# Where the cyclic program of four engines jumps back: another first step, the same cyclic order

### What is the reference?

```python
    x = _layernorm(x + _L0_gnn_ref(x, adj, ...), axis=-1)        # steps with number 0 and 1
    x = _layernorm(x + _L1_gnn_ref(x, adj, adj[None], ...), axis=-1)   # number 2, 8 heads
    x = _layernorm(x + _L2_gnn_ref(x, adj, L2_gnn_W, L2_gnn_a), axis=-1)   # number 3, 4 heads
    x = _layernorm(x + _L3_gnn_ref(x, adj, L3_gnn_W, L3_gnn_a), axis=-1)   # number 4, 4 heads

def _L2_gnn_ref(x, adj, W, a):
    Wh = jnp.einsum('bnf,hfd->bhnd', x, W)
    e = ei[:, :, :, None] + ej[:, :, None, :]        # ei, ej: Wh times the halves of a
    e = jnp.where(e > 0, e, ALPHA * e)
    e = jnp.where(adj[None, None] > 0, e, MASK_VAL)
    att = jax.nn.softmax(e, axis=-1)
    h = jnp.einsum('bhij,bhjd->bhid', att, Wh)
    return jax.nn.elu(h.transpose(0, 2, 1, 3).reshape(B, N, H * hs))
```

### What was edited?

The lists of SyncE, TensorE, VectorE and ScalarE are rotated: the same steps follow one another in the same cyclic order, but another step is first, and a step that comes to stand before the jump instead of after it, or after it instead of before, has its `~` changed by one. GpSimd's list is only wrapped differently. The jump back moves

- on SyncE from between `fw.3` and `f1.3.0` to between `f1.1.0` and `fw.4`
- on TensorE from between `h.1.1` and `score.3` to between `heads.2.7.1` and `wide_out.0.2`
- on VectorE from between `rows.3.0` and `rows.3.1` to between `norm.4` and `score.3.0`
- on ScalarE from between `rows.3` and `h.1.0` to between `step.2.6` and `elu.4.0`

```diff
 SCHEDULE = {
     "sync": """
-        ~~f1.3.0 ~~f1.3.1 ~~f1.3.2 ~~f1.3.3 ~fw.1 ~f1.1.0 ~~fw.4 ~~f1.4.0 ~~f1.4.1
-        ~~f1.4.2 ~fw.2 ~~f1.4.3 ~f1.2.0 fw.0 ~f1.2.1 ~f1.2.2 f1.0.0 ~f1.2.3 ~f1.2.4 ~f1.2.5 ~f1.2.6 ~f1.2.7
-        ~fw.3""",
+        ~~fw.4 ~~f1.4.0 ~~f1.4.1 ~~f1.4.2 ~fw.2 ~~f1.4.3 ~f1.2.0 fw.0 ~f1.2.1 ~f1.2.2 f1.0.0 ~f1.2.3 ~f1.2.4
+        ~f1.2.5 ~f1.2.6 ~f1.2.7 ~fw.3 ~f1.3.0 ~f1.3.1 ~f1.3.2 ~f1.3.3 fw.1 f1.1.0""",
     "tensor": """
-        ~~score.3 ~h.1.2 ~h.1.3 ~rows.1 ~~heads.3.0.0 ~~heads.3.1.0 ~score.1 ~~heads_n.3.0.0 ~~heads.3.2.0
...
-        ~heads.2.4.1 wide_out.0.1 ~skip.1 ~heads.2.6.0 ~heads.2.5.1 ~heads.2.6.1 ~heads.2.7.0 ~heads.2.7.1
-        wide_out.0.2 wide_out.0.3 ~oT skip.3 ~wout.0 ~wout.1 mlp2.0 mlp2.1 ~xT.3 ~h.3.0 ~h.3.1 ~h.3.2 ~h.3.3
-        ~rows.3 h.1.0 h.1.1""",
+        ~wide_out.0.2 ~wide_out.0.3 ~~oT ~skip.3 ~~wout.0 ~~wout.1 ~mlp2.0 ~mlp2.1 ~~xT.3 ~~h.3.0 ~~h.3.1
...
+        ~heads.2.6.0 ~heads.2.5.1 ~heads.2.6.1 ~heads.2.7.0 ~heads.2.7.1""",
     "vector": """
-        ~~rows.3.1 ~~score.3.1 ~~score.3.2 ~~products.3.0 ~~products.3.1 ~~rest1.3.0 ~~T.3.0 ~~rest1.3.1
...
+        ~~score.3.0 ~~rows.3.0 ~~rows.3.1 ~~score.3.1 ~~score.3.2 ~~products.3.0 ~~products.3.1 ~~rest1.3.0
...
         ~residual2.1 fold.3.1 ~stats.2.1 ~stats.2.2 ~stats.2.3 ~norm.2 ~~stats.4.1 ~~stats.4.2 ~~stats.4.3
-        ~~norm.4 ~score.3.0 ~rows.3.0""",
+        ~~norm.4""",
     "scalar": """
-        ~h.1.0 ~h.1.1 ~~exps.3 ~h.1.2 ~h.1.3 ~~step.3.0 ~~step.3.1 ~rows.1 ~~step.3.2 ~~step.3.3 ~exps.1
...
-        ~all_v.0 ~all_v.1 ~step.2.4 ~all_v.2 ~all_v.3 ~step.2.5 ~step.2.6 ~~elu.4.0 ~step.2.7 ~~elu.4.1
-        elu.0.0 elu.0.1 elu.0.2 ~oT elu.0.3 mlp2.0 ~xT.3 ~h.3.0 ~h.3.1 mlp2.1 ~h.3.2 ~h.3.3 ~rows.3""",
+        ~~~elu.4.0 ~~step.2.7 ~~~elu.4.1 ~elu.0.0 ~elu.0.1 ~elu.0.2 ~~oT ~elu.0.3 ~mlp2.0 ~~xT.3 ~~h.3.0
+        ~~h.3.1 ~mlp2.1 ~~h.3.2 ~~h.3.3 ~~rows.3 ~h.1.0 ~h.1.1 ~~exps.3 ~h.1.2 ~h.1.3 ~~step.3.0 ~~step.3.1
...
+        ~~step.4.0 ~~step.4.1 ~rows.2 h.0.0 ~~step.4.2 ~exps.2 h.0.1 h.0.2 h.0.3 rows.0 ~~step.4.3 ~step.2.0
+        ~step.2.1 ~step.2.2 exps.0 ~step.2.3 ~all_v.0 ~all_v.1 ~step.2.4 ~all_v.2 ~all_v.3 ~step.2.5 ~step.2.6""",
...
```

More of the change, by code:

```diff
@@ L50 @@
-        wide_out.0.2 wide_out.0.3 ~oT skip.3 ~wout.0 ~wout.1 mlp2.0 mlp2.1 ~xT.3 ~h.3.0 ~h.3.1 ~h.3.2 ~h.3.3
-        ~rows.3 h.1.0 h.1.1""",
+        ~wide_out.0.2 ~wide_out.0.3 ~~oT ~skip.3 ~~wout.0 ~~wout.1 ~mlp2.0 ~mlp2.1 ~~xT.3 ~~h.3.0 ~~h.3.1
+        ~~h.3.2 ~~h.3.3 ~~rows.3 ~h.1.0 ~h.1.1 ~~score.3 ~h.1.2 ~h.1.3 ~rows.1 ~~heads.3.0.0 ~~heads.3.1.0
+        ~score.1 ~~heads_n.3.0.0 ~~heads.3.2.0 ~~heads_n.3.0.1 ~~heads_n.3.1.0 ~~heads_n.3.1.1 ~~heads.3.0.1
+        ~~heads.3.1.1 ~~heads_n.3.2.0 ~~heads.3.3.0 ~~heads_n.3.2.1 ~~heads.3.2.1 ~~heads.3.3.1
@@ new lines @@
+        ~~heads_n.3.3.0 ~~heads_n.3.3.1 ~~skip.0 xT.0 ~res.0 ~wide_out.1.0 ~res.1 ~wide_out.1.1 ~wide_out.1.2
+        ~wide_out.1.3 mlp1.0 mlp1.1 mlp1.2 mlp1.3 ~~xT.4 ~~h.4.0 ~~h.4.1 ~~h.4.2 ~~h.4.3 ~xT.2 ~skip.2
+        ~~rows.4 ~h.2.0 ~h.2.1 ~h.2.2 ~~score.4 ~h.2.3 h.0.0 ~rows.2 h.0.1 h.0.2 ~score.2 h.0.3
+        ~~heads_n.4.0.0 rows.0 ~~heads.4.0.0 ~~heads_n.4.0.1 ~~heads.4.1.0 ~~heads.4.0.1 ~~heads_n.4.1.0
+        ~~heads.4.1.1 ~~heads.4.2.0 ~~heads.4.2.1 ~~heads_n.4.1.1 ~~heads_n.4.2.0 ~~heads.4.3.0
@@ L52 @@
+        ~~heads_n.4.2.1 ~~heads.4.3.1 score.0 ~all_v.0 ~all_v.1 ~~heads_n.4.3.0 ~~~skip.4 ~~heads_n.4.3.1
+        ~heads.2.0.0 ~heads.2.0.1 ~heads.2.1.0 ~all_v.2 ~all_v.3 ~heads.2.2.0 ~heads.2.1.1 ~heads.2.2.1
+        ~heads.2.3.0 den wide_out.0.0 ~heads.2.3.1 ~heads.2.4.0 ~heads.2.5.0 ~heads.2.4.1 wide_out.0.1 ~skip.1
+        ~heads.2.6.0 ~heads.2.5.1 ~heads.2.6.1 ~heads.2.7.0 ~heads.2.7.1""",
     "vector": """
-        ~~rows.3.1 ~~score.3.1 ~~score.3.2 ~~products.3.0 ~~products.3.1 ~~rest1.3.0 ~~T.3.0 ~~rest1.3.1
@@ L54 @@
-        ~~T.3.1 ~rows.1.0 ~~N.3.0 ~rows.1.1 ~~T.3.2 ~score.1.0 ~~N.3.1 ~~T.3.3 ~score.1.1 ~~N.3.2
-        ~~combine.3.0.0 ~~N.3.3 ~wide_weights.1.0 ~~combine.3.0.1 ~wide_weights.1.1 ~~combine.3.1.0
+        ~~score.3.0 ~~rows.3.0 ~~rows.3.1 ~~score.3.1 ~~score.3.2 ~~products.3.0 ~~products.3.1 ~~rest1.3.0
+        ~~T.3.0 ~~rest1.3.1 ~~T.3.1 ~rows.1.0 ~~N.3.0 ~rows.1.1 ~~T.3.2 ~score.1.0 ~~N.3.1 ~~T.3.3 ~score.1.1
+        ~~N.3.2 ~~combine.3.0.0 ~~N.3.3 ~wide_weights.1.0 ~~combine.3.0.1 ~wide_weights.1.1 ~~combine.3.1.0
@@ L74 @@
         ~residual2.1 fold.3.1 ~stats.2.1 ~stats.2.2 ~stats.2.3 ~norm.2 ~~stats.4.1 ~~stats.4.2 ~~stats.4.3
-        ~~norm.4 ~score.3.0 ~rows.3.0""",
+        ~~norm.4""",
     "scalar": """
-        ~h.1.0 ~h.1.1 ~~exps.3 ~h.1.2 ~h.1.3 ~~step.3.0 ~~step.3.1 ~rows.1 ~~step.3.2 ~~step.3.3 ~exps.1
-        ~~elu.3.0 ~~elu.3.1 xT.0 ~elu.1.0 ~elu.1.1 mlp1.0 mlp1.1 ~~xT.4 ~~h.4.0 mlp1.2 ~~h.4.1 ~~h.4.2 mlp1.3
-        ~~h.4.3 ~xT.2 ~~rows.4 ~h.2.0 ~~exps.4 ~h.2.1 ~h.2.2 ~h.2.3 ~~step.4.0 ~~step.4.1 ~rows.2 h.0.0
-        ~~step.4.2 ~exps.2 h.0.1 h.0.2 h.0.3 rows.0 ~~step.4.3 ~step.2.0 ~step.2.1 ~step.2.2 exps.0 ~step.2.3
-        ~all_v.0 ~all_v.1 ~step.2.4 ~all_v.2 ~all_v.3 ~step.2.5 ~step.2.6 ~~elu.4.0 ~step.2.7 ~~elu.4.1
-        elu.0.0 elu.0.1 elu.0.2 ~oT elu.0.3 mlp2.0 ~xT.3 ~h.3.0 ~h.3.1 mlp2.1 ~h.3.2 ~h.3.3 ~rows.3""",
+        ~~~elu.4.0 ~~step.2.7 ~~~elu.4.1 ~elu.0.0 ~elu.0.1 ~elu.0.2 ~~oT ~elu.0.3 ~mlp2.0 ~~xT.3 ~~h.3.0
+        ~~h.3.1 ~mlp2.1 ~~h.3.2 ~~h.3.3 ~~rows.3 ~h.1.0 ~h.1.1 ~~exps.3 ~h.1.2 ~h.1.3 ~~step.3.0 ~~step.3.1
+        ~rows.1 ~~step.3.2 ~~step.3.3 ~exps.1 ~~elu.3.0 ~~elu.3.1 xT.0 ~elu.1.0 ~elu.1.1 mlp1.0 mlp1.1 ~~xT.4
+        ~~h.4.0 mlp1.2 ~~h.4.1 ~~h.4.2 mlp1.3 ~~h.4.3 ~xT.2 ~~rows.4 ~h.2.0 ~~exps.4 ~h.2.1 ~h.2.2 ~h.2.3
+        ~~step.4.0 ~~step.4.1 ~rows.2 h.0.0 ~~step.4.2 ~exps.2 h.0.1 h.0.2 h.0.3 rows.0 ~~step.4.3 ~step.2.0
+        ~step.2.1 ~step.2.2 exps.0 ~step.2.3 ~all_v.0 ~all_v.1 ~step.2.4 ~all_v.2 ~all_v.3 ~step.2.5 ~step.2.6""",
     "gpsimd": """
-        load_x ~~rest2.3.0 ~~rest2.3.1 ~~rest2.3.2 ~~rest2.3.3 ~~~store_y ~~rstd.3 ~rstd.1 ~~rest2.4.0 ~~rest2.4.1
-        ~~rest2.4.2 ~~rest2.4.3 ~rest2.2.0 ~rest2.2.1 ~rest2.2.2 ~rest2.2.3 pT_sum.0 pT_sum.1 pT_sum.2 ~rstd.2
-        load_res ~~rstd.4""",
+        load_x ~~rest2.3.0 ~~rest2.3.1 ~~rest2.3.2 ~~rest2.3.3 ~~~store_y ~~rstd.3 ~rstd.1 ~~rest2.4.0
+        ~~rest2.4.1 ~~rest2.4.2 ~~rest2.4.3 ~rest2.2.0 ~rest2.2.1 ~rest2.2.2 ~rest2.2.3 pT_sum.0 pT_sum.1
+        pT_sum.2 ~rstd.2 load_res ~~rstd.4""",
 }
```

### What did one profiled run look like?

One profiled execution on the slowest core, in us unless ns is written; L12 is line 12 of the kernel. 1 busy time (PEld: TensorE's weight loads), 2 busy tenths in 40 slices (PEclk: granted clock), 3 DMA queues, 4 the chain that ended last, 5 costly groups with the idle time before them and its releaser, 6 DMA issues.

```text
span 4506.0 us, 125858 instructions
## 1 busy us (share of the span) xinstructions
PE 4033.0 (90%) x48676; PEld 3126.9 (69%) x48676; DVE 3726.4 (83%) x7308; ACT 2593.2 (58%) x4935; POOL 1002.5 (22%) x716
## 2 busy tenths in 40 slices
PE   6899998999999999999999999999999998999974
PEld 4677766777767677767677667777667777676763
DVE  5689888888888888888888888888888888888986
ACT  2566655656555656555665555665556565556552
POOL 0122212222212222212222112222122222122221
PEclk8999999999999999999999999999999999999987
DMA  2111111111111111111111111111111111111110
GB/s 73 43 42 49 58 40 46 58 42 49 53 44 47 54 41 54 50 42 51 49 42 58 43 43 58 46 45 56 42 47 58 41 49 53 44 47 53 40 48 29
DMA packets 108343, 217.11 MB, mean 48 GB/s; under 512 B 17824, under 2 KB 19616, under 8 KB 107744
## 3 DMA queue, kind: packets, MB, share of 16 engines
q1 hardware_dynamic: 93120, 158.25, 11.1%
q0 software_dynamic: 13824, 50.34, 3.3%
q10 hardware_dynamic: 800, 0.00, 0.0%
HBM read 190.58 MB, written 17.96 MB: 46 GB/s over the span
## 4 chain that ended last, share of the span: by engine, by line
PE 56%; DVE 20%; issue 12%; ACT 7%; DMA 4%; DVEq 1%; ACTq 0%; POOL 0%; SPq 0%; POOLq 0%
PE bank L1122 31%; PE bank L1203 16%; DVE tm L844 5%; ACT tm L1056 3%; PE bank L1114 3%; PE bank L1248 3%; DVE nm L850 2%; DMA f_rows<-f_dram 2%; DVE regionB L830 2%; PE bank L1231 2%; DVE zbA L741 2%; DVE regionC L837 2%; DVE regionA L732 1%; DVE qB L876 1%; ACT rows L1008 1%
## 5 line engine op out<-in xcount | busy, mean ns | idle before, releaser
L1056 ACT ACTIVATE tm<-f_rows,steep 128x512 bf16<-128x512 f32 x2048 | 1287.7, 709 | 84.7 <-PE bank L1203 47.7
L1203 PE MATMUL bank<-regionC,tm 128*128 128x65 bf16 x12288 | 493.1, 203 | 178.1 <-DVE regionC L837 152.7
L596 POOL TENSOR_TENSOR regionC<-regionC 128x520 bf16<-128x520 f32 x256 | 390.2, 1543 | 956.2 <-DVE regionC L837 956.2
L1203 PEld LDWEIGHTS bank<-regionC,tm 128*128 128x128 bf16 x12288 | 462.1, 104 | 193.3 <-issue 189.0
L590 POOL TENSOR_TENSOR rstd<-ve,minus_half 128x4 f32<-128x4 f32 x128 | 142.5, 1113 | 2006.3 <-DVE ve L809 2006.3
L1203 PE MATMUL bank<-regionC,nm 128*128 128x65 bf16 x12288 | 464.9, 197 | 45.9 <-DVE nm L850 45.7
L1203 PEld LDWEIGHTS bank<-regionC,nm 128*128 128x128 bf16 x12288 | 429.6, 99 | 57.4 <-issue 30.6
L1122 PE MATMUL bank<-wx,regionA 128*128 128x256 f32 (+1 forms) x2048 | 462.5, 381 | 2.1 <-DVE wx L632 2.1
L1122 PE MATMUL bank<-regionA 128*128 128x512 f32 x1024 | 461.8, 599 | 0.0
L1203 PEld LDWEIGHTS bank<-regionB,tm 128*128 128x128 bf16 x12288 | 400.9, 97 | 58.6 <-issue 49.3
L844 DVE TENSOR_TENSOR tm<-tm,maskT 128x2048 bf16<-128x2048 bf16 x256 | 360.6, 1409 | 83.0 <-ACT tm L1056 81.9
(11 more groups left out here) (155 smaller groups left out, 7072.8 us busy)
## 6 DMA issues: line engine op xcount, KB each, us to landing
f_rows<-f_dram SPq DMA_DIRECT2D x576, 256.0 KB, 3.2
x_in<-in_x_dram POOLq DMA_DIRECT2D x32, 512.0 KB, 4.3
xB<-in_x_dram POOLq DMA_DIRECT2D x32, 512.0 KB, 4.4
out_dram<-tC POOLq DMA_DIRECT2D x32, 512.0 KB, 3.4
w<-in_L_gnn_mlp_w_dram SPq DMA_DIRECT2D x2, 512.0 KB, 7.3
regionC<-in_adj_dram SPq DMA_DIRECT2D x1, 1024.0 KB, 8.6
wx<-in_L_gnn_W_fc_dram SPq DMA_DIRECT2D x1, 1024.0 KB, 10.8
f_dram<-rows SPq DMA_DIRECT2D x64, 2.0 KB
```

The lines of the kernel that those rows point to most:

```text
L596: gp.tensor_tensor(flat(x2, t), flat(x1, t), upper(x1, t), ALU.subtract).then_inc(L[l].rest2_ready.sem, 1)
L1056: act.activation(tm[tm_slot[job]][:, t, :], f1_rows[f1_slot["f1", l, h]][:, :], ACT.Relu, scale=STEEP, bias=L[l].steep[:, t, h:h + 1]).the ...
L1203: last = pe.matmul(out[:, t * n:(t + 1) * n], w[:, j, t * P:(t + 1) * P], x, start=(t == 0 and j == 0 and part == 0), stop=(t == NT - 1 an ...
```

### How long did it take before?

| what | value |
|---|---|
| median of 3 runs | 4509.9 us (4505.91 to 4514.98) |
| profiled execution, time | 4507.61 us |
| profiled execution, span | 4506.0 us |
| TensorE busy | 4033.0 us, 90% |
| VectorE busy | 3726.4 us, 83% |
| ScalarE busy | 2593.2 us, 58% |
| GpSimd busy | 1002.5 us, 22% |
| chain that ended last | PE 56%, DVE 20%, issue 12%, ACT 7%, DMA 4% |

### Did it help?

New time over old: 1.0205, so slower.

The changed kernel takes 4603.41 us (median of 4 runs, 4600.68 to 4606.42) against 4511.95 us for the kernel before (4505.91 to 4514.98): the ratio is 1.0205, 95% interval 1.0187 to 1.0222. That is 91.5 us more. The loop's body runs 28 times, so each engine jumps back 27 times (the 28th compare-and-branch, at the loop's end, isn't taken and shows as 83 ns on TensorE); 91.5 us are 3.4 us for each jump. The prediction was 4525 us with a range up to 4548 us, so the direction was right and the size was not. The kernel before was run again beside the experiments, and its medians there are 4509.0 us (first four experiments) and 4506.7 us (the last); what an experiment gained or lost is said against these.

The account below looks back on a forecast made before the run. It took the chain running through TensorE without a gap at wide_out.0.2 as the path: 28 jumps times (3.1 - 2.25) is +24 us, less some VectorE slack about +15 us, giving 4525 us, range 4492 to 4548 us.

Parts of the forecast that it names:

- TensorE's jump adds about 3.1 us a round: Just before wide_out.0.2, some 3.8 us of jump less about 0.7 us covered: 3.1 us more a round, wholly on the path.
- The queued products cover perhaps 0.7 us: Before wide_out.0.2, the short queued head products hide perhaps 0.7 of some 3.8 us of TensorE's jump.
- VectorE's jump gives 2.25 us a round: Behind norm.4 VectorE's jump hides in 2.45 us of idle; score.3 starts at 2244.24 instead of 2246.5: 2.25 us less a round.
- The jumps of ScalarE and SyncE are free: Moving the jumps back of ScalarE and SyncE was taken to cost nothing.
- VectorE's slack is lost at once: Some slack that VectorE gains around TensorE's jump and loses at once brings the sum from +24 to about +15 us.
- The strongest way to the other side: TensorE's jump mostly waits for queued products, exposing only 1.75 us: 4496 us; chance of faster by over 0.2% 0.27.
- 28 jumps: The loop's jumps were counted as 28, each costing (3.1 - 2.25) us: +24 us.

Follow-up runs that it names:

- first four experiments: TensorE's list alone rotated 4681.49 us; VectorE's alone 4487.12 us; changed kernel with TensorE's old list 4487.39 us, with TensorE's jump between rows.1 and heads.3.0.0 4452.66 us.
- the last: Changed kernel with TensorE's jump two steps later, between wide_out.0.3 and oT: 4420.67 us, ratio 0.9811 to the kernel before.

### Why was the prediction wrong?

What holds: the change hides VectorE's jump, exposes TensorE's, and the second costs more than the first gives. The main cause of the measured 91.5 us is TensorE's jump between `heads.2.7.1` and `wide_out.0.2`: each of the 27 jumps costs 6.8 us there, 3.9 us of idle and 2.7 us because the sixteen products behind it run at a lower granted clock and take 9.85 instead of 7.11 us (means over all jumps). With TensorE's list alone rotated the kernel took 4681.5 us, 172 us more than before; with TensorE's list put back and all else changed it took 4487.4 us, 22 us less than before. With the jump only two steps later, behind the sixteen long products, it took 4420.7 us, and with the jump where TensorE waits for VectorE ahead of `heads.3`, 4452.7 us.

Step by step:

- "TensorE's jump adds about 3.1 us a round" was the term that failed. It measured 6.8 us. The larger part of the error, 2.7 us, is the clock: the prediction counted idle time and not what the idle does to the products after it. The granted clock went from 1.00 to 0.50 for the first 5 us behind the gap. The trace of the kernel before could have told: the eight 258-wide products behind the old gap took 3.81 us, with a granted clock of 0.50 (the number ahead of the last two), and the eight in front of it 1.91 us.

```profile
2242.33 1.91 PE L1122 MATMUL bank<-wx,xTA 128*128 128x258 f32 x8
...
2247.06 3.81 PE L1122 MATMUL bank<-wx,xTA 128*128 128x258 f32 x8
...
2246.50:2251.00 4.50, 4.33 (x10) 3.02 (x10) 3.69 (x8) 0.99 (x5) 0.00 (x0) 0.50 0.50 159
```

The smaller part, 0.8 us, is the idle, 3.9 us and not 3.1: the jump took 3.6 us at its old place, which the prediction used, and 4.36 us at the new one.
- "The queued products cover perhaps 0.7 us" was right: the jump was sent at 2254.2, and they ran until 2254.75. The work that is queued decides what a jump costs; this was read correctly but not carried to its end: the same jump behind sixteen 444 ns products is covered entirely.
- "VectorE's jump gives 2.25 us a round" was somewhat small: the stretch behind `rows.3` became 2.6 us shorter. Part of this may again be the clock, since the products behind `score.3` now take 2.01 us and not 3.81 us; no run separates it. It also needed both moves: with VectorE's jump moved alone, TensorE's jump still held `score.3`, and the kernel gained 22 us only, 0.8 us a jump.
- "The jumps of ScalarE and SyncE are free" was right: with them moved as well, 4487.4 us, without, 4487.1 us.
- "VectorE's slack is lost at once", for which about 9 us were taken off the sum, was a guess with no row behind it; the rest of the round did become 0.7 us shorter, about 20 us in all.
- The strongest way to the other side, that the long jump is a wait for queued products to end, is out: with 0.55 us of them left the jump took 4.36 us, and with 7 us left 3.62 us. Its length doesn't follow the queue but the fetch of an instruction packet: over the 189 jumps of the seven traces, when that packet has landed and when TensorE goes on have a correlation of 0.98.
- "28 jumps": 27 are taken, which moves the predicted sum by 1 us only.

With the measured terms the sum is 183 us lost at the new place, less 70 us behind `rows.3`, less 20 us elsewhere: 93 us.

### What carries over to other kernels?

Look up each engine's jump back in the profile and what stands on both sides of it. An engine whose jump takes microseconds wants long instructions in front of it, enough to run through the whole jump (4420.7 us here); a wait of its own behind it is the second choice (4452.7 us here, as in some rounds TensorE stopped again a little later). A rotation of the cyclic list does this without changing any work. When a gap is put into TensorE's stream, price the gap and then also the first products behind it at half the clock, by the rows of such products elsewhere in the same trace.

### What did the runs show of the hardware?

The jumps cost very different times on the five engines. In one round of the changed kernel (loop's line):

```profile
L456 ACTq COMPARE_BRANCH  x1: 45/45/45, 2239.2 to 2239.2; - x1
L456 ACTq FUSED_REGOPS  x1: 59/59/59, 2239.4 to 2239.4; - x1
...
L456 DVEq COMPARE_BRANCH  x1: 63/63/63, 2282.5 to 2282.5; - x1
L456 DVEq FUSED_REGOPS  x1: 74/74/74, 2285.3 to 2285.3; - x1
```

ScalarE goes on 0.2 us after its jump, VectorE 2.8 us; GpSimd (0.2 us) and SyncE (0.3 us) are like ScalarE. VectorE's shows as a short record and a gap, TensorE's as one long record: medians of 3.6 to 4.4 us over the loop's records by its place, and 83 ns for the last one, at the loop's end, that isn't taken. VectorE and TensorE have the most instructions a round.

The trace's DMA records show what the two long ones wait for. In the changed kernel, between the sending of TensorE's jump and its going on (2254.2 to 2258.6), one single DMA packet starts on the whole core, and it is of the kind instruction; between VectorE's jump and its going on (2282.5 to 2285.3) there is one of that kind too, on another queue (queue, kind: packets, MB, share of 16 DMA engines' time):

```profile
q8 instruction: 1, 0.02, 2.8%
...
q14 instruction: 1, 0.01, 0.9%
```

It is so at all 27 jumps in each of the seven traces. A packet of 16 KB on the first queue starts about 1.0 us (median; 1.4 us where the jump stands in TensorE's idle time) after TensorE's jump, and TensorE goes on about 1.5 us after the packet's end; for VectorE it is a packet of 8 KB, 1.0 us after the jump, and VectorE goes on 1.3 to 1.5 us after its end. ScalarE, GpSimd and SyncE go on after 0.2 to 0.3 us, and in that time hardly ever does such a packet start (at most at 4 of the 27 jumps of one of them in a trace). That a queue serves this engine or that is inferred from these times. The Trainium skill, page "Runtime: NRT & Kernel Launch", section "Instruction fetch mechanics", says that a taken branch whose target is outside the two pages of instructions that are held forces a DMA fetch of it before execution goes on. The trace agrees, with these packets. No run here changed the size of a loop, so it isn't shown that ScalarE's shorter list is why it needs no fetch. TensorE's jump is longer in front of `wide_out.0.2`, 4.3 to 4.4 us against 3.6 to 3.8 us at the three other places, because its packet takes longer there: 1.8 us on the mean in the changed kernel and 1.7 us with TensorE's list alone rotated, against 1.0 to 1.3 us in the other five. Over the 189 jumps the packet's end and TensorE's going on have a correlation of 0.98. Why the packet takes longer there stays open. The second stops with the jump in TensorE's idle time look the same: each of the 17 ends 1.3 to 1.6 us after such a packet does.

How much time TensorE's queue covers is a matter of its instructions' length: 0.55 us with short head products in front of the jump, 7 us with 444 ns ones. The Trainium skill, page "Advanced Engine Details and Errata", section "Engine Queue Depths", gives TensorE a depth of 64; the sixteen products with their weight loads, which the trace has outstanding at the jump, are 32 and would fit.
